# Linear attention's last 17 blocks merged with the node stage of the FFN, edge sums on VectorE, standard deviations in groups of four

## The edit

The 17 late blocks of linear attention (j = k + 8) are done step by step within the 25 steps of the node stage, k. The node stage starts with the blocks 0 to 7, whose linear attention is complete. The division of `acc` and its sum into `x_sb` are done block by block by VectorE (`add_edges`) in place of GpSimd. The square roots and reciprocals of the deviations are done by groups of four blocks. The queries come in parts of one column half each, through one PSUM bank, and their exponentials have buffers of their own. PSUM banks are reassigned (context product 7, turned blocks and projection 1, node transposes 0, query 6), most of them with one buffer where there were two, and the loops of the node stage are unrolled.

```diff
-        norm_r = slicing([1, INNER])
+        late_qexp = [slicing([P, INNER])]
+        norm_r = late_qexp[0][0:1, :]
         xn4 = spare[:, 4 * F:8 * F].rearrange("p (s f) -> p s f", s=4)
         bias_b = slicing([P, INNER])
         rnorm = place3(INNER)
-        tokT = slicing([DH, INNER])
+        late_qexp.append(slicing([P, INNER]))
+        tokT = late_qexp[1][0:DH, :]
...
-        POST = [(8, 13), (13, 18), (18, 25), (0, 8)]
+        beside = lambda k: k + EARLY if k + EARLY < NB else None
+        query_part = lambda k: next(((qn, c) for qn in range(EARLY // 4 + 1, NCH) for c in range(FC) if k == qn * 4 - EARLY - 3 + c), None)
+        stat_group = lambda b: slice(b // 4 * 4, b + 1) if b % 4 == 3 or b == NB - 1 else None
...
-            pool.wait_ge(S("rden_ready"), 1)
-            for b0, b1 in POST:
-                at = acc[:, b0:b1, 0:F].rearrange("p b (h d) -> p b h d", h=H)
-                ins = g.tensor_tensor(at, at, rden[:, b0:b1, :].unsqueeze(3).to_broadcast([P, b1 - b0, H, D]), ALU.mult)
-                if b0 >= EARLY:
-                    ins.then_inc(S("acc_scaled"), 1)
-                else:
-                    own.link(ins)
-                    g.tensor_tensor(x_sb[:, b0:b1, :], x_sb[:, b0:b1, :], acc[:, b0:b1, 0:F], ALU.add).then_inc(S("early_added"), 1)
...
+            def elu_part(qn, c):
+                n, bank = width(qn), pb[c] if qn < EARLY // 4 else pb[6]
+                act.wait_ge(S("q_ps"), qn * FC + c + 1)
+                s_.activation(qT[qn][:, c, 0:n], bank[:, 0:n], ACT.Relu).then_inc(S("qrelu_ready"), 1)
+                if qn > 0:
+                    act.wait_ge(S("q_ready"), (qn - 1) * FC + c + 1)
+                s_.activation((q_exp[:, c, 0:n] if qn < EARLY // 4 else late_qexp[c][:, 0:n]), bank[:, 0:n], ACT.Exp).then_inc(S("qexp_ready"), 1)
...
-            elu_parts(EARLY // 4)
+            elu_part(EARLY // 4, 0)
             for c in range(FC):
                 act.wait_ge(S("comb_ps"), c + 1)
                 s_.activation(comb[:, c, :], pb[3 + c][:, :], ACT.Copy).then_inc(S("comb_ready"), 1)
             act.wait_ge(S("bias_ps"), 1)
             s_.activation(bias_b[:, :], pb[2][:, :], ACT.Copy).then_inc(S("bias_b_ready"), 1)
-            for b in range(EARLY, NB):
-                if b % 4 == 0 and b // 4 + 1 < NCH:
-                    elu_parts(b // 4 + 1)
-                take_turned(b)
-
-            act.wait_ge(S("stats"), 2)
-            s_.activation(rstd[:, :], rstd[:, :], ACT.Sqrt).then_inc(S("sqrt_done"), 1)
-
-            def node_block(b, u):
...
+            def normalise_node(b):
+                act.wait_ge(S("rstd_ready"), 2 + b // 4)
+                if b >= 4:
                     act.wait_ge(S("swx_ps"), b - 3)
-                s_.activation(xn4[:, u % 4, :], x_sb[:, ds(b, 1), :].rearrange("p b f -> p (b f)"), ACT.Identity,
-                              bias=nmr[:, ds(b, 1)], scale=rstd[:, ds(b, 1)]).then_inc(S("xn_ready"), 1)
+                s_.activation(xn4[:, b % 4, :], x_sb[:, b, :], ACT.Identity, bias=nmr[:, b:b + 1], scale=rstd[:, b:b + 1]).then_inc(S("xn_ready"), 1)
+
+            def take_node(b):
                 act.wait_ge(S("xnT_ps"), NB + b + 1)
-                s_.activation(xnT[:, u % 2, :, :].rearrange("p c n -> p (c n)"), pb[u % 2][:, 0:FC * P], ACT.Copy).then_inc(S("xnT_ready"), 1)
-
-            def slice_exp(b, u):
+                s_.activation(xnT[:, b % 2, :, :].rearrange("p c n -> p (c n)"), pb[0][:, 0:FC * P], ACT.Copy).then_inc(S("xnT_ready"), 1)
+
+            def slice_exp(b):
                 act.wait_ge(S("logit_ready"), b + 1)
                 for h in range(H):
-                    lg = logit[:, u % 2, h * G:(h + 1) * G]
-                    s_.activation(lg, lg, ACT.Exp, bias=top[:, u % 2, h:h + 1]).then_inc(S("lexp_ready"), 1)
-            act.wait_ge(S("rstd_ready"), 2)
-            for b in range(4):
-                node_block(b, b)
-                if b > 0:
-                    slice_exp(b - 1, b - 1)
-            with act.Fori(0, (NB - 5) // 4) as i:
-                for u in range(4, 8):
-                    node_block(i * 4 + u, u)
-                    slice_exp(i * 4 + u - 1, u - 1)
-            for b in range((NB - 5) // 4 * 4 + 4, NB):
-                node_block(b, b)
-                slice_exp(b - 1, b - 1)
-            slice_exp(NB - 1, NB - 1)
+                    lg = logit[:, b % 2, h * G:(h + 1) * G]
+                    s_.activation(lg, lg, ACT.Exp, bias=top[:, b % 2, h:h + 1]).then_inc(S("lexp_ready"), 1)
+            group_sqrt(3)
+            normalise_node(0)
+            take_node(0)
+            normalise_node(1)
+            take_node(1)
+            normalise_node(2)
+            group_sqrt(EARLY - 1)
+            slice_exp(0)
+            take_node(2)
+            normalise_node(3)
+            slice_exp(1)
+            for k in range(NB):
+                j = beside(k)
+                if j:
+                    take_turned(j)
+                if k + 3 < NB:
+                    take_node(k + 3)
+                if k and beside(k - 1) and stat_group(beside(k - 1)):
+                    group_sqrt(beside(k - 1))
+                if k + 2 < NB:
+                    slice_exp(k + 2)
+                if query_part(k):
+                    elu_part(*query_part(k))
+                if k + 4 < NB:
+                    normalise_node(k + 4)
...
+            def query(qn, c):
+                n = width(qn)
+                pe.wait_ge(S(f"xq_here{qn % 2}"), sum(min(4, NB - q * 4) for q in range(qn % 2, qn + 1, 2)) * 16)
+                pe.wait_ge(S("qexp_ready"), qn * FC + c)
+                for f in range(FC):
+                    ins = mm(pb[6][:, 0:n], wqT[:, f, c * P:(c + 1) * P], xq[qn][:, f, 0:n], start=f == 0, stop=f == FC - 1)
+                ins.then_inc(S("q_ps"), 1)
...
-            for b in range(2):
-                transposes(b, b)
-                logits(b, b)
-            transposes(2, 2)
-            slice_turn(0, 0, first=True)
-            with pe.Fori(0, (NB - 5) // 4) as i:
-                for u in range(1, 5):
-                    slice_turn(i * 4 + u, u)
-            for b in range((NB - 5) // 4 * 4 + 1, NB - 3):
-                slice_turn(b, b)
-            logits(NB - 1, NB - 1)
-            weighted(NB - 3, NB - 3)
-            weighted(NB - 2, NB - 2)
-            weighted(NB - 1, NB - 1, last=True)
+            for b in range(3):
+                transposes(b)
+                if b < 2:
+                    logits(b)
+            for k in range(NB):
+                j = beside(k)
+                if j:
+                    attend(j)
+                if k + 2 < NB:
+                    logits(k + 2)
+                if j:
+                    turn_over(j)
+                if k + 3 < NB:
+                    transposes(k + 3)
+                weighted(k)
+                if j:
+                    project(j)
+                if query_part(k):
+                    query(*query_part(k))
...
-                if b >= EARLY:
-                    dve.wait_ge(S("acc_scaled"), 1 + sum(b >= b1 for _, b1 in POST[:-1]))
-                    dve.wait_ge(S("lin_added"), b + 3)
-                    own.link(tt(x_sb[:, b, :], x_sb[:, b, :], acc[:, b, 0:F], ALU.add))
-                    node_sums(b)
+                at = pb[2 + b % 2][0:m, 0:F] if b < EARLY else pb[1][0:m, F:2 * F]
+                tt(x_sb[0:m, b, :], x_sb[0:m, b, :], at, ALU.add).then_inc(S("lin_added"), 1)
+
+            def denominators(b0, b1):
+                own.link(ts(rden[:, b0:b1, :], acc[:, b0:b1, F:ROW], 1e-12, None, ALU.add))
+                own.link(v.reciprocal(rden[:, b0:b1, :], rden[:, b0:b1, :]))
+
+            def add_edges(b):
+                at = acc[:, b, 0:F].rearrange("p (h d) -> p h d", h=H)
+                own.link(tt(at, at, rden[:, b, :].unsqueeze(2).to_broadcast([P, H, D]), ALU.mult))
+                dve.wait_ge(S("lin_added"), b + 3)
+                own.link(tt(x_sb[:, b, :], x_sb[:, b, :], acc[:, b, 0:F], ALU.add))
+                own.link(v.bn_stats(bn6[:, b, :], x_sb[:, b, :]))
+                own.link(v.bn_aggr(mv[:, b, :], bn6[:, b, :]))
+                g = stat_group(b)
+                if g:
+                    ts(rstd[:, g], mv[:, g, 1], LN_EPS, None, ALU.add).then_inc(S("stats"), 1)
+
+            def group_rstd(b):
+                g = stat_group(b)
+                dve.wait_ge(S("sqrt_done"), 2 + b // 4)
+                own.link(v.reciprocal(rstd[:, g], rstd[:, g]))
+                stt(nmr[:, g], mv[:, g, 0], -1.0, rstd[:, g], ALU.mult, ALU.mult).then_inc(S("rstd_ready"), 1)
...
-            own.link(ts(rden[:, :, :], acc[:, :, F:ROW], 1e-12, None, ALU.add))
-            v.reciprocal(rden[:, :, :], rden[:, :, :]).then_inc(S("rden_ready"), 1)
+            denominators(0, EARLY)
+            add_edges(0)
             dve.wait_ge(S("bx_ps"), 1)
             tt(bias_r, bias_r, pb[2][0:1, :], ALU.add).then_inc(S("bias_ready"), 1)
```

(165 more changed lines are left out.)

## The computation

```python
xn = _layernorm(x)                                   # 3125 nodes x 256, 50000 edges, all f32
x = x + gnn(xn, W, ...) + mix(xn, Wq, Wkv, Wproj, bproj)
x = x + ffn(_layernorm(x), ...)

# gnn, its end: sums over the edges of each node, divided by the sum of the weights
w = w / (segment_sum(w, dst) + 1e-12)[dst]           # here: divided after the sum
out = segment_sum(h_src * w[..., None], dst)
# mix: linear attention, 8 heads of 32
q = elu(q) + 1.0; k = elu(k) + 1.0
attn = einsum(q, context) / maximum(einsum(q, k_sum), 1e-06)
out = attn @ Wproj.T + bproj
# ffn, its node stage: 8 heads, 64 slices of 64
slice_weights = softmax((x_mid @ W_slice + b_slice) / temp, axis=-1)
slice_token = einsum('bhnc,bhng->bhgc', fx_mid, slice_weights)
```

## The kernel as it stood

| what | value |
|---|---|
| median of three runs | 1182.8 us |
| the profiled execution, its own time | 1179.02 us |
| its span in the trace | 1177.1 us |
| mean granted TensorE clock | 0.943 of full speed |
| TensorE busy | 974.7 us (83%) |
| VectorE busy | 715.8 us (61%) |
| ScalarE busy | 558.9 us (47%) |
| GpSimd busy | 481.4 us (41%) |
| edge loop's last sum ends | about 902.0 us |
| first block of the node stage normalised from | 977.84 us |
| last weighted sum (starts 1086.58, takes 1.98) ends | 1088.6 us |

### One profiled run, no edit

One profiled execution on the slowest core, in us unless ns is written; L12 is line 12 of the kernel. 1 busy time (PEld: TensorE's weight loads), 2 busy tenths in 40 slices (PEclk: granted clock), 3 DMA queues, 4 the chain that ended last, 5 costly groups with the idle time before them and its releaser, 6 DMA issues.

```text
span 1177.1 us, 17794 instructions
## 1 busy us (share of the span) xinstructions
PE 974.7 (83%) x4784; PEld 733.4 (62%) x4785; DVE 715.8 (61%) x1628; ACT 558.9 (47%) x1331; POOL 481.4 (41%) x517
## 2 busy tenths in 40 slices
PE   2999999999967778777778777777787776999998
PEld 2877777777746666565656656566554552433787
DVE  2733222222246787787887878788878785777312
ACT  2144333333337656666665666666621224775220
POOL 3200000000775776777776777777702201333000
PEclk9799999999897999999998999999979897999699
DMA  7423333333363544545454454554421000000011
GB/s 252 123 84 124 124 124 124 124 124 124 133 199 119 176 144 126 179 141 177 141 160 143 143 179 142 152 166 145 143 91 54 23 1 0 0 0 0 1 46 64
DMA packets 53382, 132.78 MB, mean 113 GB/s; under 512 B 10595, under 2 KB 31713, under 8 KB 46818
## 3 DMA queue, kind: packets, MB, share of 16 engines
q0 software_dynamic: 20288, 57.31, 17.5%
q1 hardware_dynamic: 29342, 71.89, 16.2%
q10 hardware_dynamic: 3716, 3.15, 0.8%
HBM read 96.96 MB, written 35.35 MB: 112 GB/s over the span
## 4 chain that ended last, share of the span: by engine, by line
PE 60%; DVE 23%; issue 6%; ACT 5%; DVEq 4%; SPq 1%; DMA 1%; POOL 0%; ACTq 0%; POOLq 0%
PE bank L851 15%; PE bank L905 11%; DVE arena L1319 5%; PE bank L876 5%; PE bank L1134 4%; PE bank L890 4%; PE bank L840 3%; DVE work L1281 3%; DVE arena L1310 3%; DVE work L1289 2%; PE bank L1044 2%; DVEq L51 2%; PE bank L1051 2%; PE bank L946 2%; ACT work L738 2%
## 5 line engine op out<-in xcount | busy, mean ns | idle before, releaser
L475 POOL DMA_INDIRECT arena<-table,idxT x416 | 396.2, 952 | 152.4 <-issue 116.2
L1319 DVE TENSOR_TENSOR arena<-arena,bank 128x264 f32 x416 | 177.9, 428 | 72.4 <-PE bank L905 59.4
L851 PE MATMUL bank<-arena,spare 128*128 128x264 f32 x800 | 188.3, 388 | 2.4 <-ACT arena L564 2.4
L905 PE MATMUL bank<-arena,weights 128*128 128x264 f32 x544 | 157.4, 422 | 35.6 <-DVE arena L1319 22.4
L851 PEld LDWEIGHTS bank<-arena,spare 128*128 128x128 f32 x800 | 147.8, 190 | 26.5 <-ACT arena L564 3.7
L905 PEld LDWEIGHTS bank<-arena,weights 128*128 128x128 f32 x544 | 98.7, 202 | 55.7 <-DVE arena L1319 26.8
L876 PE MATMUL bank<-adst,work 128*128 x832 | 110.9, 291 | 21.8 <-issue 21.8
L1310 DVE TENSOR_TENSOR arena<-arena,bank 128x1024 f32<-128x1024 f32 x104 | 124.8, 1202 | 1.7 <-ACT arena L667 1.1
L876 PEld LDWEIGHTS bank<-adst,work 128*128 128x128 f32 x832 | 106.7, 208 | 30.1 <-issue 29.3
L1224 DVE COPY arena<-bank 128x264 f32<-128x264 f32 x100 | 43.2, 432 | 129.3 <-PE bank L851 129.3
L464 POOL TENSOR_TENSOR x_sb<-x_sb,bproj_b 128x6400 f32<-128x6400 f32 x1 | 13.8, 13757 | 234.1 <-PE bank L833 234.1
(11 more groups left out here) (271 smaller groups left out, 1494.3 us busy)
## 6 DMA issues: line engine op xcount, KB each, us to landing
dst_bc<-dstl SPq DMA_DIRECT2D x26, 1024.0 KB
table<-arena SPq DMA_DIRECT2D x25, 1056.0 KB, 3.9
arena<-table,idxT POOLq DMA_INDIRECT x416
xnT_kept<-spare SPq DMA_DIRECT2D x25, 128.0 KB, 1.7
x_sb<-in_x SPq DMA_DIRECT2D x1, 3072.0 KB
out<-spare SPq DMA_DIRECT2D x24, 128.0 KB, 1.7
arena<-xnT_kept SPq DMA_DIRECT2D x17, 128.0 KB, 2.6
arena<-in_L_gnn_W ACTq DMA_DIRECT2D x1, 2048.0 KB
```

Source lines behind the costliest of these rows:

```text
L475: g.indirect_dma_start(rows[:, g_ % 3, t, :], None, table_rows, bass.IndirectOffsetOnAxis(idxT[:, k:k + 1].bitcast(U32), 0)).then_inc(S(f" ...
L851: ins = mm(pb[2 + r % 2][:, 0:ROW], xnT[:, s, c, :], w_t[:, c, r, :], start=(c == 0), stop=(c == FC - 1))
L905: mm(sums[(u * SG + t) % 3][:, 0:ROW], oh[mo][:, t, :], rows[:, slot, t, :], start=True, stop=True).then_inc(S("msg_ps"), 1)
L1319: tt(at, at, sums[(u * SG + t) % 3][:, 0:ROW], ALU.add).wait_op(S("acc_added"), added_before, "sem-ge").then_inc(S("acc_added"), 1)
```

## On the chip

Change in run time: +0.58%.

The changed kernel took 1189.84 us (median of 20 runs, 1180.59 to 1200.2), the kernel before 1182.72 us (20 runs): the ratio is 1.0058, with a 95% interval from 1.0033 to 1.0084. It is slower by about half a per cent, where a faster kernel of 1178 us (1166 to 1191) had been forecast. The profiled execution took 1183.26 us, with a span of 1181.5 us against 1177.1.

The account below looks back on a forecast made before the run. VectorE was taken to bound the merged steps; start 27, merged steps 120, groups 6 and last eight steps 28.5 gave about 181.5 us against 186.6 for the two stages. Expected 1178 us, range 1166 to 1191.

Parts of the forecast that it names:

- What bounds the merged steps: VectorE, at about 6.3 us.: Merged steps: VectorE sets the pace at about 6.3 us a step, against 5.8 to 6.6 us of TensorE work.
- Steps with a part of the queries and its elu 8.2 us (narrow ones 7.0): Eight merged steps with a query part: elu waits for exponentials, then two ScalarE passes; 8.2 us, two narrow ones 7.0.
- the square roots of the deviations, in five groups, 1.2 us each: Each of five groups of deviations waits for a 1.28 us table load; 1.2 us each, 6 in all.
- After a square root ScalarE loads the exponentials' table again, and that hides.: ScalarE's way back to the exponentials' table hides behind a wait, as the load at 966.94 does.
- From the end of the edge loop to the first merged step, 27 us.: Start, before the merged steps: 27 us, of which eight blocks' edge sums 13, softmax and waits the rest.
- Eight node steps left at TensorE's pace 28.5.: Last eight node steps, after the merged ones: they run at TensorE's pace and take 28.5 us.
- The strongest way to the other side, waits of 14 us for TensorE in the merged steps.: Engines take turns in merged steps: 0.5 us more in each of 17, 0.7 with elu; 1192 us; slower 0.28.

## Review

### Why the prediction was wrong

The forecast was a faster kernel, 1178 us; the change made it slower, 1189.84 us against 1182.72. The main cause of the outcome is the order of VectorE's softmax work in the last eight steps of the node stage, those that have no linear attention beside them (the lone steps; the 17 ahead of them are the merged steps). For each block VectorE takes the maxima of the logits, ScalarE the exponentials, and VectorE norms them, which is to divide them by their sum. The change takes a block's maxima only after the block before it is normed, so norm (1.57 us), maxima (1.65) and ScalarE's exponentials (2.05) follow one another: 5.26 us a step (6.89 in the first, which has the table loads of the last group of square roots), and 38.7 us for the stretch. With the maxima first in these eight steps and nothing else changed, the stretch took 31.9 us and the kernel 1174.73 us, a ratio of 0.9951 (0.9916 to 0.9986) to the kernel before, against 1.0058 (1.0033 to 1.0084) without. The same order put into the kernel before cost it 31.5 us in its node stage (110.8 to 142.3). With the late square roots left out instead, the kernel came to a ratio of 0.9966 (0.9927 to 1.0005), so they cost about as much; but 6 us of theirs were in the forecast, and nothing of the order's.

Step by step:

- **What bounds the merged steps: VectorE, at about 6.3 us.** Right: plain steps took 6.20 us from one scaling of the attention to the next.
- **Steps with a part of the queries and its elu 8.2 us (narrow ones 7.0); the square roots of the deviations, in five groups, 1.2 us each.** Each missed, and it is luck that the misses cancelled. Elu steps took 7.70 us, the narrow ones 7.95 and 6.43. The steps with a group took 7.34, so 1.14 more than a plain one, but two of the steps after them took 9.4 instead of 7.70, as TensorE had idled 1.93 us ahead of one of them and did its weighted sum in 3.44 us instead of 1.88. With the late square roots left out, the 17 steps took 116.0 us instead of 125.7, and the eight last ones 36.8 instead of 38.7: 11.6 us for the groups in place of 6 (8.6 against another execution with the same square roots). The forecast of the 17 with four of the groups was about 125.
- **After a square root ScalarE loads the exponentials' table again, and that hides.** Right for the waits: in one such step this second load (989.22 to 990.50) ends before VectorE has the maxima (991.14). The Trainium skill (ScalarE: Activation LUTs, What ACT_TABLE_LOAD costs) gives 1283 ns for a load and 1380 ns of drain beside it, about 2.66 us a switch. The trace agrees with the load, 1.28 us; of a drain it shows nothing here, as the square root began 1.30 us after its load did.
- **From the end of the edge loop to the first merged step, 27 us.** Right: 25.4, with the elu passes at 0.69 us each, where two took 6.45 us beside GpSimd's products in the kernel before.
- **"Eight node steps left at TensorE's pace 28.5."** This is the step that failed. 28.5 is seven times 4.07 us, the pace of the node stage before, whose maxima ran two blocks ahead; it was carried over to one where they run one ahead. The diff showed it: the loop before norms block b and then takes the maxima of b + 2, the loop after norms k + 1 and takes those of k + 2. The durations were all in hand, and 1.6 + 1.65 + 2.05 gives 5.3. With the fifth group's 1.2 us, which falls into it, the stretch was to take 29.7 us; it took 38.7. Seven times 1.19 us more a step are 8.3 of these 9.0 us, and the fifth group, 1.9 us instead of 1.2, is the rest. Without the 9.0 us the two stages would have taken 180.8 us against 186.6, about the gain that was forecast. The edit of the order gave back 6.8 of them.
- **The strongest way to the other side, waits of 14 us for TensorE in the merged steps.** It did not happen: the 17 steps took what was forecast. It named the wrong steps; the lone ones were never doubted.

In the trace of the changed kernel TensorE waits for the normalised rows in each lone step, which reads like a cause and isn't one. With the normalisation moved ahead of the exponentials and a second bank for the transposes, the wait of 1.36 us stood before the logits, as 1.34, and the stretch was again 38.7 us long.

Part of the outcome lies beyond the two stages, and its cause stays open. The profiled tail took 91.1 us at a granted clock of 0.82 against 88.5 at 0.85, with no change in its code; it took 85.7 at 0.88 in an execution of the kernel with the normalisation ahead of the exponentials and a second bank, whose last eight steps were as long. The other runs show such a term too. Their mean times are 1188.5 us (changed, mean clock 0.933) and 1180.5 (before, 0.940). A straight line through each kernel's times over their mean clocks gives 1183.1 and 1180.9 at a clock of 0.940, so that about 2 of the 8 us stand at equal clock and the rest goes with more time at the lower level. With the maxima first the line gives 1176.7, and these 6.4 us less are close to the 6.8 us of the stretch; its runs also had a higher mean clock, 0.943. Whether the waits of the lone steps bring the lower clock is not shown: with products added to TensorE there, the mean clock was 0.936 and the ratio 1.0045 (1.0008 to 1.0082), but these products raised its busy time only from 28.2 to 30.9 us of 38.7.

### What to carry to other kernels

When two loops are merged or a loop is rewritten, write down for each pair of engines how many blocks the first runs ahead of the second, before and after. A pace read from the old loop holds only while that lead stays; if it falls to one, add up the durations along the circle (here 1.57, 1.65 and 2.05 us of two engines) instead of taking the busiest engine. And look at the steps at the end, where the partner work has run out: the merged steps hid the short lead behind VectorE's other work, the lone ones did not. The Trainium skill (Perfetto Trace Analysis, Optimization Strategy) says that regimes with different most-contended engines may gain from being interleaved. This case agrees once the lead is kept: the whole change, interleaving and the rest together, then took 0.9951 of the time of the kernel before.

### What the runs showed of the hardware

- Time goes with TensorE's granted clock by more than the change made: executions of the changed kernel went from 1180.59 us at a mean clock of 0.942 to 1196.81 at 0.923, about 7.8 us for 0.01. After an idle time of 1.93 us in one place and 2.38 in another, the four products of a weighted sum took 3.44 and 3.56 us instead of 1.88, at a granted clock of 0.54 and 0.52, so most of them ran at 1.2 GHz and not at 2.4. The Trainium skill (TensorE: Matmul & The Clock Gate, What's actually happening) has it that the lower level is the default and that activity releases it; these rows agree in that the lower level stands behind idle time.
- A table load of ScalarE starts ahead of the wait of its function: in the kernel before it ran at 966.94 us, the square root it was for at 976.65. There the load cost nothing; in a merged step with a group, where the input was there already (step from 985.63 us), VectorE waited 1.18 us for the square root.
